# Moving the first shared-network block into the last attention batch of a fused attention and mixture-of-experts kernel

### Which function is being tuned?

```python
x = L0_attn_hidden_states                        # 16 x 512 x 256, fp32
x = x + _layernorm(attention(_layernorm(x)))     # 8 heads, 4 KV heads, D = 128, rotary, causal
x = x + _layernorm(ffn(_layernorm(x)))

def ffn(xf):                                     # xf: 8192 x 256
    shared = jax.nn.silu(xf @ shared_w1.T) * (xf @ shared_w2.T) @ shared_w3.T     # hidden size 1024
    scores = jax.nn.sigmoid(xf @ router_w.T)
    _, top_idx = jax.lax.top_k(scores + expert_bias, 2)                           # 2 of 8 experts
    gates = scores * one_hot(top_idx).sum(axis=-2)
    h12 = jnp.einsum('td,ehd->teh', xf, w12); h1, h2 = jnp.split(h12, 2, axis=-1)
    h = jax.nn.silu(h1) * h2 * gates[:, :, None]
    return shared + jnp.einsum('teh,edh->td', h, w3)
```

### What was edited?

The first shared block (block 0) leaves the routing phase. Its weights are loaded into buffers of the last attention batch that are dead by then, split, and its eight ups and downs stand between the last batch's own steps on TensorE, ScalarE and VectorE; for this block the up has one pair of banks instead of two. The exponential and the reciprocal of the scores move there too. The routing phase begins with block 1 (`BEGIN`); the choice of experts goes with block 1, the placing of rows with block 2 (`PLACE`), the splitting of expert weights stays with two blocks after that. In the last phase the add of a block into the output stands after the first quarter of the next fetch instead of after all of it, and in its second block the normalizing and adding come later (`begins`). The diff, cut to its core:

```diff
+        wk_s, wv_s = wkv_s[:, :, :, 0:NKV * D], wkv_s[:, :, :, NKV * D:2 * NKV * D]
...
+        ring, t_ps, o_ps, y_ps, s_ps = [banks[0], banks[2]], banks[1], banks[3], banks[4:6], banks[6:8]
+        stages = [wkv_in[:, 1].rearrange("p k n -> p (k n)"), xn[:].rearrange("p i c -> p (i c)"),
+                  x_in[:].rearrange("p i c -> p (i c)")]
...
+            def load_early(n):
+                src, split, shape = shared_w[n]
+                wait_if_any(sp, early_lo, n - 2)
+                sp.dma_start(shape(stages[n % 3]), src).then_inc(early_loaded[n % 3], 16)
             def work(b, first, last):
                 for p in range(NP):
+                    if last and p == 2:
+                        sp.wait_ge(xT_hi, B * KC)
+                        sp.wait_ge(xn_ready, B)
+                        for n in range(3):
+                            load_early(n)
+                    if last and p == 3:
+                        sp.wait_ge(turned_stored, (B - 2) * 16)
+                        sp.wait_ge(ring_free, ring_base(b) + RING_ROPE[2] + 3)
+                        shared.load(sp, 0, 0)
...
+            load_early(3)
+            load_early(4)
+            sp.wait_ge(scores_ready, last_units)
+            shared.load(sp, 1, 1)
+            load_early(5)
...
-            for u in (3, 4):
-                transposes(B - 1, NP - 1, u)
-            for h in range(2):
-                values(B - 1, NP - 1, h)
+            transposes(B - 1, NP - 1, 3)
+            pe.wait_ge(ring_free, router_end)
+            pe.wait_ge(early_lo, 2)
+            shared.up(pe, 0, 0, 0)
+            transposes(B - 1, NP - 1, 4)
+            shared.up(pe, 0, 0, 1)
+            values(B - 1, NP - 1, 0)
+            pe.wait_ge(early_lo, 3)
+            pe.wait_ge(exp_ready, last_units)
+            shared.down(pe, 0, 0, 0)
+            values(B - 1, NP - 1, 1)
             for h in range(2):
                 out_projection(B - 1, NP - 1, h)
-            end = ring_base(B - 1) + RING_ROUTER_END
-            transpose_xn2(B - 1, end, RING_START + RING_ROUTER_END)
-            route(end, RING_START + RING_ROUTER_END)
+            shared.up(pe, 0, 0, 2)
+            shared.down(pe, 0, 0, 1)
+            shared.up(pe, 0, 0, 3)
+            shared.down(pe, 0, 0, 2)
+            pe.wait_ge(early_lo, 5)
+            shared.up(pe, 0, 0, 4)
+            shared.down(pe, 0, 0, 3)
+            shared.up(pe, 0, 0, 5)
+            transpose_xn2(B - 1, router_end, [t_ps, o_ps])
+            pe.wait_ge(early_lo, 6)
+            shared.down(pe, 0, 0, 4)
+            route(router_end, [t_ps, o_ps])
+            shared.up(pe, 0, 0, 6)
+            shared.down(pe, 0, 0, 5)
+            shared.up(pe, 0, 0, 7)
+            shared.down(pe, 0, 0, 6)
+            shared.down(pe, 0, 0, 7)
...
+            def early_high(n):
+                src, split, shape = shared_w[n]
+                act.wait_ge(early_loaded[n % 3], 16 * (n // 3 + 1))
+                high_part(split(HI), shape(stages[n % 3])).then_inc(early_hi, 1)
...
+            def unit(m):
+                shared.silu(act, 0, m)
+                shared.high(act, 0, m)
+            pT_high(B - 1, NP - 1, 3)
+            shared.silu(act, 0, 0)
+            pT_high(B - 1, NP - 1, 4)
+            shared.high(act, 0, 0)
+            early_high(2)
+            shared.silu(act, 0, 1)
+            early_high(3)
+            shared.high(act, 0, 1)
+            oT_high(B - 1, NP - 1, 0)
+            early_high(4)
+            oT_high(B - 1, NP - 1, 1)
+            act.wait_ge(y_full, B * NH)
+            early_high(5)
+            unit(2)
             y_apply(B - 1, range(NT))
+            unit(3)
+            unit(4)
             x2_apply(B - 1, range(NT))
+            unit(5)
+            shared.split_x_high(act, 1, 1, 1)
+            unit(6)
+            act.wait_ge(ring_free, router_end + KC + 2)
+            act.activation(logits[:], logits[:], ACT.Exp, scale=-1.0).then_inc(scored, 1)
+            unit(7)
...
+            def score():
+                dve.wait_ge(scored, 1)
+                dve.tensor_scalar(logits[:], logits[:], 1.0, None, ALU.add).then_inc(scored, 1)
+                dve.wait_ge(scored, 2)
+            def invert(tiles):
+                dve.reciprocal(logits[:, tiles], logits[:, tiles])
+            pT_low(B - 1, NP - 1, 3)
+            shared.product(dve, 0, 0)
+            pT_low(B - 1, NP - 1, 4)
+            shared.low(dve, 0, 0)
+            early_low(2)
+            shared.product(dve, 0, 1)
+            early_low(3)
+            shared.low(dve, 0, 1)
+            oT_low(B - 1, NP - 1, 0)
+            early_low(4)
+            oT_low(B - 1, NP - 1, 1)
             y_statistics(B - 1)
+            early_low(5)
+            unit(2)
+            unit(3)
             x2_statistics(B - 1, range(NT))
-            end = ring_base(B - 1) + RING_ROUTER_END
-            copy_xn2T(B - 1, end, RING_START + RING_ROUTER_END)
-            keep_logits(B - 1, end, RING_START + RING_ROUTER_END)
+            unit(4)
+            shared.product(dve, 0, 5)
+            copy_xn2T(B - 1, router_end, [t_ps, o_ps])
+            shared.low(dve, 0, 5)
+            shared.split_x_low(dve, 1, 1)
+            keep_logits(B - 1, router_end, [t_ps, o_ps])
+            unit(6)
+            score()
+            invert(slice(0, TOKEN_TILES // 2))
+            unit(7)
+            invert(slice(TOKEN_TILES // 2, TOKEN_TILES))
...
+    def one_bank(j):
+        return alone and isinstance(j, int) and j == 0
+    def h_bank(j, m):
+        return 0 if one_bank(j) else (m + 1) % 2
...
+            wait_if_any(pe, hidden_ready, j * units + m - (0 if one_bank(j) else 1))
+            for w, bank, full in ((w1_s, h1_ps[h_bank(j, m)], h1_full), (w2_s, h2_ps[h_bank(j, m)], h2_full)):
...
+        BEGIN = 1
+        PLACE = BEGIN + 1
+        SPLIT = BEGIN + 2
...
+                slot_work(j, j % 2, j // 2 + 1, j == BEGIN, j == half - 1)
...
+            shared.split_x_low(pool, BEGIN + 1, (BEGIN + 1) % 2)
...
+                pe.wait_ge(shared.output_ready, 2)
...
-            act.activation(prob, logits[:], ACT.Exp, scale=-1.0).then_inc(exp_done, 1)
-            split_high(act, range(2))
-            shared.split_x_high(act, 0, 0, 1)
...
+                        if m == 0:
+                            add_bias()
+                            find_best()
...
-                    if isinstance(j, int) and j == 1:
+                    if j == PLACE:
...
-            score()
             set_up()
-            split_low(dve, range(2))
-            shared.split_x_low(dve, 0, 0)
-            add_bias()
-            find_best()
-            by_twos(dve, half, work, heads=half - 2)
...
-            return 2 if isinstance(j, int) and j == 0 else 4
+            return 2 if begins(j) else 4
+        def begins(j):
+            return isinstance(j, int) and j < 2
...
+                    if i == 1:
+                        halfway()
...
-                    fetch(c + 2, q, nth, False)
-                    add_to_output(c, q)
+                    fetch(c + 2, q, nth, False, lambda: add_to_output(c, q))
...
-                    if m == (units - 1 if first_ else 6 if last else 5):
+                    if m == (units - 1 if begins(j) else 6 if last else 5):
...
-                    first_add = 6 if first_ else 5
+                    first_add = 6 if begins(j) else 5
```

More of the change, by code:

```diff
@@ L83, in attention_phase @@
 def attention_phase(nc, x, wq, wk, wv, wo, router_wT, rope_tables, masks, x1, xn2, xn2T_kept, xs, logits,
-                    x1_stored, xn2_stored, turned_stored, xs_filled):
+                    x1_stored, xn2_stored, turned_stored, xs_filled, shared, shared_w, wq_s, wkv_s, kq_all, xnT,
+                    oT_all, rope_c, roped_all, ident, banks):
     with ExitStack() as ctx:
@@ L214, in attention_phase @@
         y_full = sem("y_full")
+        early_loaded = [sem(f"early_loaded{n}") for n in range(3)]
+        early_hi = sem("early_hi")
+        early_lo = sem("early_lo")
+        scored = sem("scored")
         x_rows = x.rearrange("b (i p) c -> b p i c", p=P)
@@ L242, in ring_unit, with ring_pair @@
             return ring_base(b) + offset, ring[(RING_START + offset) % 2]
+        router_end = ring_base(B - 1) + RING_ROUTER_END
+        last_units = B * NP * NU
+        def ring_pair(bank0):
+            return [ring[(bank0 + k) % 2] for k in range(2)]
         block = ctx.enter_context(nc.Block())
@@ L419, in route @@
                         for k in range(KC):
-                            mm = pe.matmul(ring[(bank0 + n) % 2][:, (i % 2) * NE:(i % 2 + 1) * NE],
+                            mm = pe.matmul(pair[n][:, (i % 2) * NE:(i % 2 + 1) * NE],
                                            xn2T[:, k, i * P:(i + 1) * P], router_w[:, k, :],
@@ L598, in kq_next @@
                             kq_high(b * NP + p + 1, (p + 1) % 2, j)
+                        elif j < 2:
+                            early_high(j)
+                        else:
```

(115 more changed lines are left out.)

210 lines of the change are left out of this document (93 added, 117 removed).

### Where does the old version spend its time?

The page is one execution under the profiler, slowest core; times in us unless marked ns, Lnnn a source line. Parts: engine busy times, 40 slices in busy tenths (PEclk is TensorE's granted clock), DMA queues, the critical chain, the costliest instruction groups (busy, mean ns, idle before and its releaser), DMA issues. The chain is left out here.

```text
span 2353.4 us, 46382 instructions
## 1 busy us (share of the span) xinstructions
PE 2219.6 (94%) x13698; PEld 1903.6 (81%) x13699; DVE 1435.6 (61%) x3462; ACT 1439.1 (61%) x3610; POOL 940.5 (40%) x986
## 2 busy tenths in 40 slices
PE   5999999999999999999999957999999999989997
PEld 4888888888888888888888756888878888878886
DVE  5677767677677776767766637543334444446665
ACT  4777777777777777777777733443345555534443
POOL 3343444444345344444444400677400000066664
PEclk9999999999999999999999978999999999999999
DMA  4323323332332332333223312564233333345664
GB/s 123 76 69 79 90 67 79 95 80 72 84 98 67 80 91 65 80 94 80 75 81 89 90 47 82 178 216 164 97 98 103 104 103 103 98 138 138 162 160 90
DMA packets 178352, 234.47 MB, mean 100 GB/s; under 512 B 20337, under 2 KB 132978, under 8 KB 178290
## 3 DMA queue, kind: packets, MB, share of 16 engines
q1 hardware_dynamic: 155778, 183.84, 27.4%
q0 software_dynamic: 22512, 49.83, 8.0%
HBM read 89.93 MB, written 93.32 MB: 78 GB/s over the span
## 5 line engine op out<-in xcount | busy, mean ns | idle before, releaser
L888 POOL TENSOR_TENSOR kq<-roped,kq 128x512 fp32r<-128x512 f32 x192 | 247.4, 1288 | 388.5 <-ACT kq L506 388.5
L999 PE MATMUL bank<-rows_T,shared_w_split 128*128 128x512 f32 x1536 | 382.1, 398 | 18.5 <-DVE rows_T L984 17.3
L358 PE MATMUL s_ps<-kq 128*128 128x512 f32 (+3 forms) x1536 | 329.4, 338 | 28.7 <-POOL kq L888 28.7
L999 PEld LDWEIGHTS bank<-rows_T,shared_w_split 128*128 128x128 f32 x1536 | 282.1, 190 | 78.1 <-issue 15.1
L882 POOL TENSOR_TENSOR roped<-rope_c,wq_in 128x512 f32<-128x512 f32 x192 | 248.1, 1292 | 242.7 <-DMA wq_in<-rope_s 214.7
L513 ACT ACTIVATE probs<-s_ps,neg_max 128x512 f32<-128x512 f32 (+3 forms) x512 | 268.1, 533 | 86.7 <-DVE neg_max L680 84.2
L674 DVE TENSOR_TENSOR pT<-t_ps,pT 128x512 fp32r<-128x512 f32 (+3 forms) x512 | 231.1, 483 | 136.1 <-ACT pT L506 135.2
L384 PEld LDWEIGHTS o_ps<-pT,v_split 128*128 128x128 f32 x1536 | 245.7, 190 | 53.8 <-DVE pT L674 18.1
L358 PEld LDWEIGHTS s_ps<-kq 128*128 128x128 f32 x1536 | 239.6, 193 | 54.1 <-issue 37.2
L384 PE MATMUL o_ps<-pT,v_split 128*128 128x512 f32 (+3 forms) x1536 | 269.9, 325 | 4.6 <-DVE pT L674 2.4
L506 ACT ACTIVATE pT<-t_ps 128x512 fp32r<-128x512 f32 (+3 forms) x512 | 202.0, 435 | 109.1 <-PE t_ps L370 107.5
(11 more groups left out here) (166 smaller groups left out, 3968.8 us busy)
## 6 DMA issues: line engine op xcount, KB each, us to landing
wq_in<-rope_s SPq DMA_DIRECT2D x384, 128.0 KB, 2.3
expert_rows<-filler SPq DMA_DIRECT2D x136, 128.0 KB, 2.0
rows_T<-expert_rows SPq DMA_DIRECT2D x136, 128.0 KB, 2.0
expert_results<-e_y SPq DMA_DIRECT2D x136, 128.0 KB, 1.7
x_in<-_attn_hidden_states_dram SPq DMA_DIRECT2D x16, 512.0 KB, 4.1
x_res<-_attn_hidden_states_dram SPq DMA_DIRECT2D x16, 512.0 KB, 5.6
out_dram<-yn SPq DMA_DIRECT2D x16, 512.0 KB, 3.5
xn<-wkv_in SPq DMA_DIRECT2D x16, 512.0 KB, 3.0
```

Of the source, the lines that this page charges most:

```text
L358: pe.matmul(bank[:, c0:c0 + keys], kq[:, p % 2, 1 + h, a, i * P:(i + 1) * P], kq[:, p % 2, 0, c, 0:keys], start=(n == 0), stop=False)
L888: pool.tensor_tensor(kq[:, parity, j, LO, :], roped[:, r, :], kq[:, parity, j, HI, :].bitcast(F32), ALU.subtract).then_inc(kq_lo, 1)
L999: mm = pe.matmul(bank[:], w[:, a, k, m * P:(m + 1) * P], xT[q][:, c, k, :], start=(n == 0), stop=(n == 3 * KC - 1))
```

### What were the times without the change?

| | before |
|---|---|
| median of 3 runs | 2348.56 us (2348.35 to 2350.28) |
| the profiled execution's own time | 2354.98 us |
| span of the profile | 2353.4 us |
| PE (TensorE matmul) busy | 2219.6 us, 94% |
| DVE (VectorE) busy | 1435.6 us, 61% |
| ACT (ScalarE) busy | 1439.1 us, 61% |
| POOL (GpSimd) busy | 940.5 us, 40% |

### Did it help?

Change in run time: -0.82%.

| | before | after |
|---|---|---|
| median | 2349.14 us (2348.35 to 2350.28, 4 runs) | 2330.86 us (2330.29 to 2332.83, 4 runs) |
| ratio to before, 95% interval | 1 | 0.9918 (0.9902 to 0.9934) |
| the profiled execution's own time | 2354.98 us | 2330.29 us |
| span of the profile | 2353.4 us | 2328.7 us |
| PE busy | 2219.6 us, 94% | 2205.2 us, 95% |

The account below looks back on a forecast made before the run. The prediction took TensorE, busy 94% of the span, as the bound, with GpSimd's transfers then delaying the experts. 18 us up to the experts plus 5 us in the last phase made 23 us: 2326 us, range 2317 to 2336 us.

Parts of the forecast that it names:

- block 1 start near 1430: Seam between attention and routing: block 1 starts near 1430, 33 us earlier than 1462.81.
- about 3 us of barrier: Step from attention to block 1: about 3 us for the barrier after attention's end near 1427.
- attention's tail: End of attention: block 0's estimated 34 us, some 15 swallowed by waits, the other 19 lengthen it from 1407.97 to about 1427.
- only about half of the earlier start would count: Routing phase: with placing in block 2, 18 us of block 1's 33 us earlier start reach the experts.
- forecast 1683: GpSimd's row transfers in routing: begin at 1482, 52 us after 1430, and end at 1683, no earlier than before.
- the experts start at 1696: End of routing: experts begin near 1696 instead of 1713.79, 18 us gained.
- the 13 us of the prediction: Transfers' end to experts: estimated 13 us for landing, loading the experts' first rows, turning them and the phase change.
- In the last phase the later adds should free the 4.16 us wait: Last phase: later adds should remove TensorE's 4.16 us wait, part of 5 us booked there.
- the 5 us that the prediction booked there: Last phase: freeing the 4.16 us wait and about 1 us from the earlier output add, 5 us more.
- The earlier output add: Last phase: adding a block to the output earlier should bring about 1 us at the end.

### Why was the prediction right in its total and wrong in one of its terms?

The main cause of the measured 18.3 us is that the first shared block's matmuls now stand in time in which TensorE idled at the end of attention. With the same block placed behind the last batch's own steps the kernel took 1.0017 of the time before; with it between them it took 0.9918, and with it between them and the last phase left as before, 0.9898 (0.9879 to 0.9917). In the trace the block after it (block 1, the first of the routing phase) starts at 1424.99 us instead of 1462.81. Of these 37.8 us, 22.3 reach the first matmul of the experts phase, which starts at 1691.53 instead of 1713.79, because it now waits for GpSimd's transfers of rows.

Part of this gain is TensorE's clock: before, the last batch's own matmuls behind the 14.02 us hole ran slowly. These are busy times by stretch in the kernel before, the first from the end of the output projection to the logits, the second its part behind the hole, the third up to the first shared matmul (columns: stretch, length, then busy time and instructions of PE, PEld, DVE, ACT and POOL, then the granted clock of TensorE, DMA share and GB/s):

```profile
1387.60:1408.00 20.40, 5.58 (x25) 5.05 (x24) 5.15 (x19) 4.01 (x8) 5.47 (x9) 0.60 0.22 77
1401.60:1408.00 6.40, 5.55 (x24) 5.05 (x24) 1.56 (x3) 0.00 (x0) 0.00 (x0) 0.50 0.46 164
1408.00:1421.60 13.60, 0.00 (x0) 0.02 (x1) 8.81 (x14) 3.78 (x5) 0.00 (x0) 0.50 0.54 168
```

And after, the last stretch being the changed kernel's wait at the end of the routing phase:

```profile
1387.60:1408.00 20.40, 19.74 (x116) 16.98 (x114) 9.87 (x25) 9.29 (x17) 7.10 (x9) 1.00 0.08 27
1408.00:1425.00 17.00, 14.55 (x97) 13.08 (x97) 10.51 (x16) 7.76 (x11) 0.00 (x0) 1.00 0.17 62
...
1663.90:1683.70 19.80, 0.00 (x0) 0.00 (x0) 0.66 (x1) 0.00 (x0) 12.36 (x13) 0.60 0.36 120
```

Before, TensorE was granted 0.50, the 1.2 GHz level, behind the hole and in the wait after it; the last batch's 8 transposes took 1.97 us there and the router's 16 matmuls 3.58 us. After, it stayed busy at 1.00, the 2.4 GHz level, and they took 1.09 and 1.95 us, 2.5 us less in all. In the 19.8 us without a matmul at the end of the routing phase the grant falls to 0.60 on average. By the Trainium skill, page "TensorE: Matmul & The Clock Gate", section "What's actually happening", "the default state is throttled, and activity releases the throttle"; the rows agree, 0.50 in the stretch without a matmul and 1.00 in the busy ones.

Point by point:

- The prediction had block 1 start near 1430; it started at 1424.99. Half of these 5 us are the step from attention to block 1, for which the prediction booked about 3 us of barrier, a term that no run shows: TensorE waited 0.48 us there. The other half is attention's tail, which ended at 1424.51 and not near 1427; the last batch's own matmuls behind the hole, 2.5 us shorter at the higher clock, are as much, and the prediction had no term for them.
- It said that only about half of the earlier start would count, since placing the rows goes with a later block and GpSimd's transfers take 201 us. This was right: they took 203.3 us, ended at 1680.11 (forecast 1683), and TensorE waited 19.87 us for them. With half of the transfers left out that wait was gone and the ratio fell to 0.9819.
- It had the experts start at 1696, a gain of 18 us; the trace has 1691.53, a gain of 22.3 us. The term was 4 us too small: the transfers started 5 us earlier than forecast, with block 1, took 2 us longer, and from their end to the experts it was 11.4 us and not the 13 us of the prediction, an estimate without a row.
- The step that failed is "In the last phase the later adds should free the 4.16 us wait", the wait of TensorE in the second block of that phase, and with it most of the 5 us that the prediction booked there. The phase took 291.7 us after 289.8 us. The later adds of its second block left the wait in place (4.24 us) and repeated it one block later (4.31 us): GpSimd idled 10.03 us for the moments that were put later, and its next inverse deviation, which ScalarE's normalizing needs, came late. With these adds undone the second wait was gone, the phase took 285.3 us and the kernel 0.9883 of the time before. The 4.16 us wait itself was there before the second block's adds were moved, and the rows of the kernel before, first of GpSimd and then of ScalarE, show another origin:

```profile
2090.31 0.20 POOL L1827 TENSOR_TENSOR c_vare<-c_mv,c_eps 128x4 f32<-128x4 f32 x1 [2.36 <-DVE c_mv L1923]
...
2104.34 0.82 POOL L1827 TENSOR_TENSOR c_vare<-c_mv,c_eps 128x4 f32<-128x4 f32 x1
2106.74 2.08 ACT L1868 ACTIVATE c_shared<-c_shared,c_shift,c_rstd 128x256 f32<-128x256 f32 x4 [4.18 <-POOL c_shift L1832]
```

ScalarE's normalizing waited 4.18 us for GpSimd's inverse deviation, which stands behind a fetch of eight transfers; that fetch had started after GpSimd waited 2.36 us for the moments of the first block, whose adds stand late in both kernels. So the same chain runs, at least for a part of it, from the first block's late adds to the wait in the second. This origin is read from the rows; moving the first block's adds was not tried.

- The earlier output add was booked with about 1 us at the end. It brought more, and in another place: with the output add put back behind the whole fetch, the phase took 298.5 instead of 291.9 us, and the median was 3.7 us higher. It frees the buffer into which the next shared result is loaded; without it VectorE waited up to 3.75 us for that load, with it nowhere. The kernel before waits for it too, four times by 1.02 to 1.44 us, and the prediction had no term for that.
- So the total was right partly by two errors against each other, 4 us too little up to the experts' start and about 7 us too much in the last phase. The two stages sum to 20.4 us in the traces; why the medians show 18.3 was not found.

What stays open: with both changes of the last phase undone it took 291.7 us, 1.9 us more than before the change, although the ups in that trace were the shorter ones. TensorE's waits behind its first matmul there add up to 10.4 us in six places, against 7.7 us in four before the change, and VectorE's longest wait for the load of a shared result is 2.65 us against 1.44. Two loads of that phase also changed places in the diff, one of them a load of a shared result; putting them back was not tried. Placing the rows with block 1 in the changed kernel, so that the transfers start a block earlier, was not tried either.

### What carries over to other kernels?

An idle stretch of one engine inside a dependent chain is worth filling with independent work of the next stage, and the same work behind the chain may be worth nothing. Before the gain is booked, follow what else was tied to the moved block: here the placing of rows slipped one block further, a queue of transfers with 28 us to spare became the end of the phase, and 18 us of the gain were left in a wait. A wait is read at the link that came late, not at the engine that the row names: the row named VectorE, ScalarE stood before it in the chain, and GpSimd before that.

### What was not expected of the hardware?

The exponential of the scores, put between two silus, cost ScalarE two loads of its function table, 1.28 us each; around this seam the kernel before has one such load (at 1422.72), the changed kernel three, the first at 1375.25. The two new ones (its timeline in the changed kernel):

```profile
1416.66 1.28 ACT L751 ACT_TABLE_LOAD   x1
1417.96 0.63 ACT L751 ACTIVATE logits<-logits 128x512 f32<-128x512 f32 x1
1418.61 1.28 ACT L1175 ACT_TABLE_LOAD   x1
1419.90 0.60 ACT L1175 ACTIVATE gate_hidden<-bank 128x512 f32<-128x512 f32 x1
```

They stand in front of the last unit's silu, whose low part ends TensorE's 1.96 us wait before the last down. That the loads cause this wait was not tried alone, and a rival stands beside them: the last unit's product on VectorE started at 1420.75, right behind a reciprocal of 1.75 us (from 1419.08) and 0.25 us after the silu had ended.
